# Expert weights split into high and low parts ahead of the expert stages, and the first expert stage in three products

## The edit

New tensors in DRAM hold the high and the low part of every expert weight. A class `WeightParts` fills them piece by piece: SyncE loads raw pieces of 128 x 512, ScalarE makes the high parts, VectorE the low ones, SyncE stores both. For e0 this takes place in the routing stage a1, with three pieces in each of six trips; for e1 in attention, with four pieces in each of the first 16 steps and one step more for the last stores. Both expert stages load the ready parts into each buffer, and their splits on VectorE and GpSimd go. e0 makes each product of three matmuls like e1. The last bias is loaded once for all experts. The diff, cut to its core:

```diff
+        K.W0 = [dram(f"L0_parts{n}", [E0 * KC, P, 2, DIM]) for n in range(3)]
+        K.W1 = [dram("L1_parts_a", [E1 * KC, P, 2, H1]), None, dram("L1_parts_l", [E1 * (H1 // P), P, 2, DIM])]
...
-        project(K, "a1", "attn0", router=(L0_ffn_router_w1, L0_ffn_router_b1, L0_ffn_router_w2, L0_ffn_router_b2))
-        experts(K, "e0", E0, L0_ffn_expert_w1, L0_ffn_expert_b1, H0, ACT.Relu,
-                L0_ffn_expert_w2, L0_ffn_expert_b2, L0_ffn_expert_w3, L0_ffn_expert_b3)
+        project(K, "a1", "attn0", router=(L0_ffn_router_w1, L0_ffn_router_b1, L0_ffn_router_w2, L0_ffn_router_b2),
+                expert_weights=(L0_ffn_expert_w1, L0_ffn_expert_w2, L0_ffn_expert_w3))
+        experts(K, "e0", E0, L0_ffn_expert_b1, H0, ACT.Relu, L0_ffn_expert_b2, L0_ffn_expert_b3, K.W0)
         project(K, "b0", "combine", gat_weights=(L1_gnn_W, L1_gnn_att_src, L1_gnn_att_dst))
-        attention(K, L1_gnn_bias)
+        attention(K, L1_gnn_bias, L1_ffn_W1, L1_ffn_W2)
         project(K, "b1", None, gate=(L1_ffn_Wg, L1_ffn_bg))
-        experts(K, "e1", E1, L1_ffn_W1, L1_ffn_b1, H1, ACT.Gelu, None, None, L1_ffn_W2, L1_ffn_b2)
...
+            def whole_matrix(w):
+                return lambda sp, i: w[i:i + 1, :, :].rearrange("o (k p) h -> p (o k) h", p=P)
+
+            def to_parts(d):
+                return lambda sp, i, part: d[i * KC:(i + 1) * KC, :, part, :].rearrange("k p h -> p k h")
+
+            wparts = WeightParts(K, sb, sem, "wp", [(whole_matrix(w_), to_parts(d), DIM) for w_, d in zip(expert_weights, K.W0)], E0)
...
+                if router:
+                    wparts.load(sp, 0)
+                    for i in range(E0):
+                        wparts.keep(sp, i, i + 1)
+                        if i + 1 < E0:
+                            wparts.load(sp, i + 1)
+                    sp.wait_ge(wparts.kept, E0 * 32 * 3 + 1)
...
+                    if router and (not isinstance(i, int) or i < E0):
+                        wparts.lows(v, i + 1)
...
+                                if router:
+                                    wparts.highs(act, i)
...
+class WeightParts:
+
+
+    def __init__(self, K, sb, sem, tag, pieces, rounds):
+
+        self.K, self.pieces, self.rounds = K, pieces, rounds
+        n = len(pieces)
+        self.raw = [sb(f"{tag}_raw{q}", [P, 512]) for q in range(n)]
+        self.high = [sb(f"{tag}_high{q}", [P, 512]) for q in range(n)]
+        self.low = [sb(f"{tag}_low{q}", [P, 512]) for q in range(n)]
+        self.raw_in = sem(f"{tag}_raw_in")
+        self.high_made = sem(f"{tag}_high_made")
+        self.low_made = sem(f"{tag}_low_made")
+        self.kept = sem(f"{tag}_kept")
+
+    def load(self, sp, i):
+
+        for q, (source, to, cols) in enumerate(self.pieces):
+            sp.dma_start(self.raw[q][:, :].rearrange("p (r h) -> p r h", h=cols), source(sp, i)).then_inc(self.raw_in, 16)
+
+    def lift(self, eng):
+
+        n = len(self.pieces)
+        eng.sem_inc(self.high_made, n)
+        eng.sem_inc(self.low_made, n)
+
+    def keep(self, sp, i, following):
+
+        n = len(self.pieces)
+        sp.wait_ge(self.low_made, following * n + n)
+        for q, (source, to, cols) in enumerate(self.pieces):
+            for part, t in ((0, self.high[q]), (1, self.low[q])):
+                sp.dma_start(to(sp, i, part), t[:, :].rearrange("p (r h) -> p r h", h=cols)).then_inc(self.kept, 16)
+
+    def highs(self, act, i):
+
+        n = len(self.pieces)
+        act.wait_ge(self.raw_in, i * (16 * n) + 16 * n)
+        freed(act, self.kept, i * (32 * n))
+        for q in range(n):
+            self.K.nc.scalar.activation(self.high[q][:, :].bitcast(F32R), self.raw[q][:, :], ACT.Copy).then_inc(self.high_made, 1)
+
+    def lows(self, v, following):
+
+        n = len(self.pieces)
+        for q in range(n):
+            v.wait_ge(self.high_made, following * n + (q + 1))
+            self.K.nc.vector.tensor_tensor(self.low[q][:, :].bitcast(F32R), self.raw[q][:, :], self.high[q][:, :],
+                                           ALU.subtract).then_inc(self.low_made, 1)
+
+
...
+        WA = [sb(f"WA{b}", [P, 2, KC, H]) for b in range(2)]
+        WL = [sb(f"WL{b}", [P, 2, HC, DIM]) for b in range(2)]
+        WM = [sb(f"WM{b}", [P, 2, HC, H]) for b in range(2)] if deep else None
...
-                def split_last(i, b):
-
-                    before = field(gp, i * 2 + b, 3, NT)
-                    gp.wait_ge(wl_in, field(gp, i * 2 + b, 5, NT) * 32)
-                    freed(gp, tile_done[b], i)
-                    gp.sem_inc(passed, 1)
-                    nc.gpsimd.tensor_copy(BL[b][:, :], rawB[:, :])
-                    if not parted:
-                        nc.gpsimd.tensor_copy(WL[b][0][:, :, :], rawL[:, :, :]).then_inc(wl_split, 1)
-                        return
-                    nc.gpsimd.tensor_copy(WL[b][0][:, :, :], rawL[:, :, :]).then_inc(wl_high, 1)
-                    gp.wait_ge(wl_high, before + 1)
-                    nc.gpsimd.tensor_tensor(WL[b][1][:, :, :], rawL[:, :, :], WL[b][0][:, :, :], ALU.subtract).then_inc(wl_split, 1)
...
+                def load(to, in_sem, src, e, n):
+
+                    sp.dma_start(to[:, :, :, :], src[bass.ds(sp.snap(e * n), n), :, :, :].rearrange("k p t h -> p t k h")).then_inc(in_sem, 16)
+
                 def weights(i, b):
 
                     e = field(sp, i * 2 + b, 0, E - 1)
-                    before = field(sp, i * 2 + b, 3, NT)
-                    ra = sp.snap(e * DIM)
-                    rl = sp.snap(e * H)
-                    with sp.If(field(sp, i * 2 + b, 4, 1) > 0):
-                        freed(sp, wa_split, before)
-                        load(rawA, wa_in, wa_r, ra, DIM)
-                        if wm is not None:
-                            freed(sp, wm_split, before)
-                            load(rawM, wm_in, wm_r, rl, H)
-                        freed(sp, wl_split, before)
-                        load(rawL, wl_in, wl_r, rl, H)
-                        sp.dma_start(rawB[:, :], bl_r[bass.ds(ra, DIM)].partition_broadcast(P)).then_inc(wl_in, 16)
-
+                    with sp.If(field(sp, i * 2 + b, 2, 1) > 0):
+                        if not isinstance(i, int):
+                            freed(sp, pH_ready, (i * 2 + b - 2) * units + HC)
+                        load(WA[b], wa_in[b], wa_p, e, KC)
+                        if deep:
+                            if not isinstance(i, int):
+                                freed(sp, pH_ready, (i * 2 + b - 1) * units)
+                            load(WM[b], wm_in[b], wm_p, e, HC)
+                        if not isinstance(i, int):
+                            freed(sp, tile_done[b], i)
+                        load(WL[b], wl_in[b], wl_p, e, HC)
+
+                rows(0, 0)
                 weights(0, 0)
+                sp.dma_start(BA[:, :], ba.rearrange("e (c p) -> p (e c)", p=P), allow_slow_non_contiguous=True).then_inc(biases_in, 16)
+                if deep:
+                    sp.dma_start(BM[:, :], bm.rearrange("e (c p) -> p (e c)", p=P), allow_slow_non_contiguous=True).then_inc(biases_in, 16)
+                rows(0, 1)
+                sp.dma_start(BL[:, :, :], bl.partition_broadcast(P)).then_inc(bl_in, 16)
+                weights(0, 1)
                 last = last_pair(sp)
-                rows(0, 0)
-                rows(0, 1)
-                weights(0, 1)
                 with sp.Fori(1, sp.snap(last + 1)) as i:
                     for b in range(2):
                         rows(i, b)
 
                 def product(out, left, right, start, stop):
 
-                    if not parted:
-                        return nc.tensor.matmul(out, left[0], right[0], start=start, stop=stop)
                     nc.tensor.matmul(out, left[0], right[0], start=start, stop=False)
                     nc.tensor.matmul(out, left[0], right[1], start=False, stop=False)
                     return nc.tensor.matmul(out, left[1], right[0], start=False, stop=stop)
...
-                def split_others(i, b, u, before):
-
-
-                    if not parted:
-                        V.tensor_copy(WA[b][0][:, :, :], rawA[:, :, :]).then_inc(wa_split, 1)
-                        V.tensor_copy(WM[b][0][:, :, :], rawM[:, :, :]).then_inc(wm_split, 1)
-                        return lambda: None
-                    raw, high, lower = (t[:, :, :].rearrange("p k h -> p (k h)") for t in (rawA, *WA[b]))
-                    size = KC * H // HC
-                    at = slice(u * size, (u + 1) * size)
-                    V.tensor_copy(high[:, at], raw[:, at]).then_inc(wa_high, 1)
-
-                    def rest():
-                        v.wait_ge(wa_high, before * HC + (u + 1))
-                        ins = V.tensor_tensor(lower[:, at], raw[:, at], high[:, at], ALU.subtract)
-                        if u == HC - 1:
-                            ins.then_inc(wa_split, 1)
-                    return rest
-
...
+                def low_unit(i, b, u):
+
```

(112 more changed lines are left out.)

95 lines of the change are left out of this document (35 added, 60 removed).

## What the kernel has to compute

```python
def _L0_ffn_ref(features, ...):            # 6 experts, 256 -> 256 -> 256 -> 256, top 2 of 6
    h1 = relu(einsum('bsd,edh->bseh', features, expert_w1) + expert_b1)
    h2 = relu(einsum('bseh,ehf->bsef', h1, expert_w2) + expert_b2)
    expert_out = einsum('bsef,efo->bseo', h2, expert_w3) + expert_b3
    ...                                    # weighted sum of the two chosen experts

def _gat_forward(x, W, att_src, att_dst, bias, edge_index):
    h = (x @ W).reshape(n, HEADS, OUT_C)
    ...                                    # softmax over the edges into each node
    out = segment_sum(alpha[:, :, None] * h[src], dst, num_segments=n)

def _L1_ffn_ref(x, Wg, bg, W1, b1, W2, b2):  # 8 experts, 256 -> 1024 -> 256, top 2 of 8
    for e in range(E):
        h = gelu(xf @ W1[e] + b1[e], approximate=False)
        out = out + w_dense[:, e:e + 1] * (h @ W2[e] + b2[e])

x = x + _L0_gnn_ref(_layernorm(x), edge_index, ...)
x = x + _L0_ffn_ref(_layernorm(x)[None], ...)[0]
x = x + _L1_gnn_ref(_layernorm(x), edge_index, ...)
x = x + _L1_ffn_ref(_layernorm(x)[None], ...)[0]
```

## Where the time went without the edit

| | |
|---|---|
| Time, median of three runs | 3005.72 us |
| Profiled execution: its time, its span | 3001.76 us, 3000.2 us |
| PE busy | 2099.0 us (70%), 12494 matmuls |
| VectorE busy | 1611.0 us (54%) |
| ScalarE busy | 825.5 us (28%) |
| GpSimd busy | 1437.4 us (48%) |
| DMA | 292.27 MB, mean 97 GB/s |

### One profiled run, no edit

The page is one execution under the profiler, slowest core; times in us unless marked ns, Lnnn a source line. Parts: engine busy times, 40 slices in busy tenths (PEclk is TensorE's granted clock), DMA queues, the critical chain, the costliest instruction groups (busy, mean ns, idle before and its releaser), DMA issues. The chain is left out here.

```text
span 3000.2 us, 51618 instructions
## 1 busy us (share of the span) xinstructions
PE 2099.0 (70%) x12494; PEld 1845.0 (61%) x12495; DVE 1611.0 (54%) x4211; ACT 825.5 (28%) x2262; POOL 1437.4 (48%) x1457
## 2 busy tenths in 40 slices
PE   2533329898475787888877877866078898898970
PEld 2423227777354666666666666656078898888970
DVE  6365613222473556555555555556166655766555
ACT  1333302222141111111111111123044554445530
POOL 1267633333105777777777777736523322323220
PEclk8756569999787888888888888875589999999995
DMA  6212242222353444444444444422512221312207
GB/s 148 81 49 77 78 120 92 92 94 90 107 167 94 114 113 114 113 115 112 114 113 112 113 114 112 114 58 93 116 62 65 72 72 36 100 35 72 72 28 257
DMA packets 245332, 292.27 MB, mean 97 GB/s; under 512 B 102061, under 2 KB 199492, under 8 KB 245180
## 3 DMA queue, kind: packets, MB, share of 16 engines
q0 software_dynamic: 66224, 181.07, 20.9%
q1 hardware_dynamic: 165526, 97.08, 12.0%
q10 hardware_dynamic: 13544, 13.73, 1.4%
HBM read 213.94 MB, written 78.22 MB: 97 GB/s over the span
## 5 line engine op out<-in xcount | busy, mean ns | idle before, releaser
L1449 POOL DMA_INDIRECT at_G<-h_as,at_idx x850 | 806.7, 949 | 269.1 <-issue 257.3
L1600 PE MATMUL at_pAgg<-at_G,at_OH 128*128 128x260 f32 x1700 | 536.1, 480 | 162.1 <-DVE at_ACC L1498 94.0
L1063 POOL DMA_INDIRECT expert_out<-e_ob,e_to x212 | 205.1, 967 | 744.9 <-DVE e_ob L1294 712.6
L1600 PEld LDWEIGHTS at_pAgg<-at_G,at_OH 128*128 128x128 f32 x1700 | 399.3, 242 | 263.3 <-DVE at_G L1480 184.5
L1480 DVE TENSOR_TENSOR at_G<-at_G,at_pIds 128x1536 f32<-128x1536 f32 x150 | 249.8, 1666 | 148.4 <-ACT at_pIds L1565 148.4
L1267 DVE TENSOR_TENSOR e_hT_low<-e_full,e_hT_high 128x256 fp32r<-128x256 f32 x432 | 226.6, 532 | 156.3 <-ACT e_hT_high L1214 155.4
L1137 PE MATMUL e_pH<-e_xT_high,e_WA_high 128*128 128x256 f32 x864 | 257.2, 298 | 74.9 <-DVE e_xT_low L1229 67.6
L1558 ACT ACTIVATE at_OT<-at_pTr 128x384 f32<-128x384 f32 (+1 forms) x300 | 125.7, 470 | 652.8 <-PE at_pTr L1585 652.5
L1213 ACT ACTIVATE e_full<-e_pH,e_BA 128x256 f32<-128x256 f32 x432 | 218.9, 507 | 208.3 <-PE e_pH L1139 139.4
L1138 PE MATMUL e_pH<-e_xT_low,e_WA_high 128*128 128x256 f32 x864 | 249.8, 289 | 0.0
L1139 PE MATMUL e_pH<-e_xT_high,e_WA_low 128*128 128x256 f32 x864 | 249.5, 289 | 0.0
(11 more groups left out here) (294 smaller groups left out, 3686.3 us busy)
## 6 DMA issues: line engine op xcount, KB each, us to landing
e_xs<-slot_rows SPq DMA_DIRECT2D x106, 257.0 KB
at_G<-h_as,at_idx POOLq DMA_INDIRECT x850, 2.8
b_rows<-expert_out SPq DMA_DIRECT2D x14, 896.0 KB
f_rows<-expert_out ACTq DMA_DIRECT2D x14, 896.0 KB, 7.2
e_rawA<-in_L_ffn_W_dram SPq DMA_DIRECT2D x8, 1024.0 KB, 5.4
e_rawL<-in_L_ffn_W_dram SPq DMA_DIRECT2D x8, 1024.0 KB
xt_ar<-a_og SPq DMA_DIRECT2D x7, 910.0 KB, 4.5
h_as<-b_og SPq DMA_DIRECT2D x7, 910.0 KB, 4.2
```

The lines of the kernel that those rows point to most:

```text
L1063: gp.indirect_dma_start(K.YS, bass.IndirectOffsetOnAxis(ap=to[b][:, s:s + 1], axis=0), ob[b][:, s, :], None).then_inc(sent[b], 16)
L1449: gp.indirect_dma_start(G[j][:, c, :], None, K.T1, bass.IndirectOffsetOnAxis(ap=idx[j][:, c:c + 1], axis=0)).then_inc(gathered[j], 16)
L1600: last = nc.tensor.matmul(pAgg[:, 0:DIM + 4], OH[j][:, c, :], G[j][:, c, :], start=(j == 0 and c == 0), stop=(j == NJ - 1 and c == CHUNKS[ ...
```

## Forecast, written ahead of the run

It took attention to be bound by GpSimd's gathers, fed with indices by SyncE in a loop with almost no slack. Sum: 3006 + 175 - 40 - 30 + 10 = 3121 us; predicted 3115 us, range 2990 to 3240.

## On the chip

New time over old: 1.0821, so slower.

The changed kernel took 3252.24 us, the median of 8 runs (3250.78 to 3258.17), beside 3005.81 us for the kernel before on the same chip: a ratio of 1.0821, with a 95% interval of 1.0809 to 1.0833. It is slower by 246 us, on the side that was forecast but beyond the range.

The account below looks back on a forecast made before the run.

Parts of the forecast that it names:

- Attention: Attention: SyncE's wait for subtractions and its issues delay the next indices in 16 steps, 11 us each: +175 us.
- The 11 us of the forecast: Growth taken per attention step, between about 8 us for added work and up to 16 if indices queue.
- the upper bound of 260 us: Attention: indices queue behind the 3 MB of pieces, a step grows by up to 16 us, 260 in all.
- The second expert stage: Second expert stage: waits behind weight splits go, but 4 MB loads per buffer hold rows back: -30 us.
- Routing: Routing stage: the first split adds some 10 us.
- The first expert stage: First expert stage: a tile falls from 6.4 to 5.6 us, 0.8 x 50 = -40 us.
- The other side: Whole kernel: attention loses only 80 us, expert stages gain 75 and 65: 2955 us; chance of faster 0.2.
- its widest term: Attention's added loop work: +175 us, with 130 from added work alone and up to 260 if indices queue.
- the two small terms, +10 and -30: Routing's first split, +10 us, and the second expert stage's gain from splits that go, -30 us.

## Looking back

### Why the prediction was wrong: the mechanism in attention held, two other stages lost where a small loss and a gain were put

The kernel got slower by 246 us (3005.81 to 3252.24 us; ratio 1.0821, 1.0809 to 1.0833). The main cause is the order of work in SyncE's queue: the preparation of the weight parts stands in attention ahead of the fetch of the next indices, and GpSimd, which otherwise issues gathers almost without a pause, waits for them 16 times, 11.3 us each, 180.6 us in all. With the parts made in good time, so that SyncE found them ready and did its issues in idle time, attention went from 1251.5 to 1115.4 us and the kernel to 3112.5 us, with the same bytes and the same arithmetic. Point by point:

- **Attention: the mechanism right, +177.6 us measured for +175; that the number fits so well is luck.** It was said that SyncE's wait for VectorE and its issues stand in a loop of 21.3 us with almost no slack. They do: between VectorE's last use of the own rows and the fetch of the next ones 14.1 us pass instead of 0.1, and the step grew by 11.3 us to 32.6. The 11 us of the forecast were picked between 8 (work and issues) and 16 (indices behind the pieces), and the parts were off and made up for each other. Twelve issues were put at 0.45 us each, 5 us in all; they took 8.3 us, the eight stores 0.5 to 1.3 us from one to the next, and the way round the loop to the next own rows 2.6 us more, 10.9 in all. On the other hand the loop had 2 to 3 us of slack. The indices were feared to queue behind 3 MB of pieces, which gave the upper bound of 260 us. That hardly showed: the gather started 3.0 us after their issue. The bytes do slow the issues, but little: with a quarter of them stored, in as many transfers, the 10.9 us fell to 9.2 and attention to 1220.9 us. The rest is put down to the issues themselves and the turn of the loop; no run had fewer of them. VectorE's subtractions are the second part: with the parts made early and the subtractions cut from 512 to 32 columns attention took 1085.1 us instead of 1115.4. So of the 177.6 us 136 are SyncE's order and 30 the part of the subtractions that was cut. Of the 11 left, 10 would be the 0.6 us a step that the cut subtractions still take, by the same rate; that is an estimate.
- **The second expert stage: wrong sign, +40.4 us for -30.** This is the term with the largest error, 70 us. It was said that TensorE's waits behind the weight splits go, which they did (67.6 us before, 6.6 after), and that loading 4 MB per buffer would hold rows back but leave a gain. The hold-up was seen but taken too small: TensorE waited 82.3 us for rows, 14 times 5.9 us. SyncE waits for the last matrix's buffer to come free, loads 2 MB into it, and only then asks for the rows of the next tile. In the case looked at they were in use 10.3 us after their issue, where rows with nothing ahead of them landed in 2.7 us; the 2 MB took 10.8 us. With the rows asked for ahead of that load the stage took 710.4 us, 28 less than the 738.7 before the change: the gain that had been forecast was there, behind an order that took it back. TensorE's busy time for the same matmuls, which the sum left as it was, took its share: 676.8 us at a granted clock of 0.93 against 661.3 us at 0.96 with the rows first.
- **Routing: the right sign, +50.0 us for +10.** Only the added work was counted. ScalarE was given the high parts in the middle of its trip, where it waited for raw pieces 64.1 us, and with it TensorE and VectorE, which need its copies. A raw piece could only be asked for when VectorE had done the last low parts, at the end of its own trip. With the high parts moved to the end of ScalarE's trip the wait fell by 27.6 us to 36.5 and the stage by 27.9; the kernel took 3221.4 us.
- **The first expert stage: right in sign and size, -33.2 us for -40.** Three matmuls at 0.123 us replace what two records of 0.208 us did; in a quiet stretch 158 records in 20 us make 5.06 us a tile of 40 records, where 6.4 were read before and 5.6 were taken for after. The Trainium skill, page "FP8 and Floating Point Precision", section "TensorE Precision Notes", says that true FP32 takes four passes. The trace agrees in direction: three reduced-precision matmuls cost 0.37 us here, one float32 product 0.42 by the busy share. Of this stage, too, rows held back took a part: with the rows asked for ahead of the last matrix's parts it took 327.5 us instead of 346.8.
- **The projection ahead of attention and the routing ahead of the second expert stage, put at nothing: +3.6 and +8.2 us.** The 8.2 us lie at the start of the second expert stage. Its first loads are 4 MB of parts; right behind them SyncE took 6.74 us to issue a bias (0.38 before the change) and 7.78 us to issue the second tile's rows, and from the last scatter to the first transpose 33.9 us passed instead of 25.0. The 3.6 us stay unexplained.
- **The other side** (2955 us) was thought of as the case in which the indices don't queue, the subtractions hide in VectorE's gaps and both expert stages gain all that TensorE allows. The indices did not queue, but 5 us a step were too few: SyncE's burst and its turn of the loop alone took 10.9 us, and the subtractions did not hide. The first expert stage gained 33 us of the 75, the second lost.
- **The range** (2990 to 3240 us) was missed by 12 us at its upper end, although its widest term came out as forecast: the two small terms, +10 and -30, were given no room for having the same illness as the large one, and the 3115 us stand 6 us below their own sum of 3121 for no given reason. All these losses are work that was put into a queue ahead of something that another engine was waiting for, and the three repairs together (the parts made early in attention, the rows asked for first in both expert stages, the high parts at the end of ScalarE's trip), which only move work, gave 2993.05 us (ratio 0.9966, 0.9951 to 0.9981).

What stays open: how much of attention's last 11 us the subtractions are, which is only estimated, and how the 10.9 us of SyncE's burst would fall with fewer issues. In routing 22 us remain with the high parts moved, beside 36.5 us of ScalarE's waits for raw pieces: 19 of them are GpSimd's longer wait for the slots that VectorE works out (29.4 us against 10.5), 3 lie at the start of the first expert stage.

### What to carry to other kernels

Work that is moved to an idle place costs first by where it stands in each engine's queue (here 136 us in attention), and by its length only where it lies in a loop with little slack (30 us for VectorE's subtractions). Before adding anything to a queue that only issues transfers, find what comes next in that queue, who waits for it, and how long before its use it is issued now. In the kernel before, an index fetch issued every 21.3 us with almost no waits for it behind was the warning. And count the issue time of every transfer: a queue that looks idle because issues aren't counted as busy can be late after twelve of them. When a prefetch has to wait for a buffer, ask first for whatever is needed sooner and has its buffer free.

### What the runs showed of the hardware that was not expected

- SyncE's time to issue a transfer grew when the transfers ahead of it were large. In the burst shown, in attention, the first stores of 256 KB took 0.33 to 0.35 us each to issue, the later ones 0.50 to 1.03 us; with a quarter of the bytes, in as many transfers, the later ones took 0.37 to 0.39 us. Right behind 4 MB, at the start of the second expert stage, two issues took 6.74 and 7.78 us. The Trainium skill, page "DMA: Bandwidth & Descriptors", section "Anatomy of one DMA — SWDGE (gpsimd) path", gives dispatch about 50 ns and calls descriptor generation small. It says so of GpSimd's path; on SyncE's queue here no issue was below 0.33 us.
- A small transfer was held up behind large ones of the same queue in one place and not in another. Indices issued after twelve pieces of 256 KB were in use 3.0 us later, where alone they landed in 2.7 to 2.9 us. Rows of 257 KB behind one load of 2 MB landed up to 9.8 us after their issue, and the median over all tiles of the stage was 2.9 us. The same page, section "Queues, rings and completion order", says that on each DMA engine the descriptors of a ring are consumed in order; the rows agree with it. The indices don't speak against it: the last raw piece was in at 1061.08 us in the step shown, when they had been 1.7 us on their way. The twelve pieces took SyncE 8.3 us to issue and the 2 MB 0.6 us, which would make the difference; no run varied it.
